# Two of three head groups of a graph-attention layer read their rows from SBUF instead of PSUM

## The diff under test

The spreads by TensorE remain for group 0 alone. For groups 1 and 2, SP writes the 8 rows of `r_full` into DRAM and reads them back with two DMAs that hand 4 rows each to all 128 partitions: one into `r_near` (arena, 8 KB a partition), one into `sm`. ACT copies the four chunks of the turned adjacency (`adjT`, bf16) into the four score banks as these come free (`bank_adj`), so DVE reads the row from SBUF and the adjacency from PSUM; before, it was the row from PSUM and the adjacency from SBUF. ACT's own maxima read the row from SBUF. The next graph's first scores wait for step 10's edges instead of for all but the last edge of step 11.

```diff
+        r_scratch = nc.dram_tensor("r_scratch", (NH1 - HG, N), F32).ap()
+        r_near = view(26, HG, N)
...
+        def spread_at(g, j):
+            return score[j][:] if g == 0 else r_near[:, j] if g == 1 else sm[:, j]
+
+        def adj_bank(c):
+            return score[(c + HG - 1) % HG][:]
...
+            def spread_rows(b):
+                if b > 0:
+                    for g in range(1, NG):
+                        sp.wait_ge(r_landed[g], 16 * b)
+                sp.wait_ge(rows_ready, 2 * b + 2)
+                settle(sp)
+                sp.dma_start(r_scratch, r_full[HG:NH1]).then_inc(r_stored, 16)
+                sp.wait_ge(r_stored, 16 * b + 16)
+                sp.wait_ge(rlo_ready, b + 1)
+                settle(sp)
+                sp.dma_start(r_near, r_scratch[0:HG].partition_broadcast(P)).then_inc(r_landed[1], 16)
+                sp.dma_start(sm[:], r_scratch[HG:2 * HG].partition_broadcast(P)).then_inc(r_landed[2], 16)
...
             def last_maxima(b, n):
...
+                if g > 0 and c == 0:
+                    act.wait_ge(r_landed[g], 16 * b + 16)
+                    settle(act)
...
-                nc.scalar.activation(t_ring[:, n % 2], score[HG - 1][:], ACT.Relu, bias=nqT[:, c, h:h + 1]
+                nc.scalar.activation(t_ring[:, n % 2], spread_at(g, HG - 1), ACT.Relu, bias=nqT[:, c, h:h + 1]
...
+            def bank_adj(b, c):
+                if c == 0:
+                    act.wait_ge(relu_ready, b * STEPS + TT)
+                    act.wait_ge(adj_turned, (b + 1) * 16 * TT)
+                    settle(act)
+                else:
+                    act.wait_ge(edge_ready, START + b * STEPS * (HG - 1) + (TT - 1) * (HG - 1) + c)
+                nc.scalar.activation(adj_bank(c), adjT[:, c], ACT.Copy).then_inc(adj_banked, 1)
...
                     last_maxima(b, n)
+                    if TT - 1 <= n < 2 * TT - 1:
+                        bank_adj(b, n - TT + 1)
...
+                    if g > 0 and c == 0 and j == 0:
+                        dve.wait_ge(r_landed[g], 16 * b + 16)
+                        settle(dve)
+                    if g == 1 and j == 0:
+                        dve.wait_ge(adj_banked, TT * b + c + 1)
...
-                    nc.vector.scalar_tensor_tensor(out=edge_at(n, j), in0=score[j][:],
-                                                   scalar=uqT[:, c, q:q + 1], in1=adjT[:, c],
+                    nc.vector.scalar_tensor_tensor(out=edge_at(n, j), in0=spread_at(g, j),
+                                                   scalar=uqT[:, c, q:q + 1],
+                                                   in1=adjT[:, c] if g == 0 else adj_bank(c),
...
-                        pe.wait_ge(edge_ready, START + g * STEPS * (HG - 1) - 1)
+                        pe.wait_ge(edge_ready, START + g * STEPS * (HG - 1) - (HG - 1))
                     else:
                         pe.wait_ge(edge_ready, START + g * STEPS * (HG - 1))
-                        pe.wait_ge(relu_ready, g * STEPS)
...
-                    if n in (1, 5):
-
-                        for j in SPREADS:
-                            spread(b, n // TT + 1, j)
```

More of the change, by code:

```diff
@@ L273, in build @@
         rlo_ready = sem("rlo_ready")
+        r_stored = sem("r_stored")
+        r_landed = [None, sem("r_landed1"), sem("r_landed2")]
+        adj_banked = sem("adj_banked")
         r_spread = sem("r_spread")
@@ L395, in turn @@
                 next_res(b)
+                spread_rows(b)
                 turn_adj(b + 1)
@@ L406, in _ @@
             turn(B - 2, False, False)
+            spread_rows(B - 1)
             store(B - 1)
@@ L622, in last_maxima @@
                 h = g * HG + HG - 1
-                if c == 0:
-                    act.wait_ge(r_spread, b * NH1 + g * HG + SPREADS.index(HG - 1) + 1)
+                if n == 0:
+                    act.wait_ge(r_spread, b * HG + SPREADS.index(HG - 1) + 1)
+                if g > 0 and c == 0:
+                    act.wait_ge(r_landed[g], 16 * b + 16)
+                    settle(act)
                 act.wait_ge(last_edge_ready, START + b * STEPS + max(n - 1, 0))
-                nc.scalar.activation(t_ring[:, n % 2], score[HG - 1][:], ACT.Relu, bias=nqT[:, c, h:h + 1]
+                nc.scalar.activation(t_ring[:, n % 2], spread_at(g, HG - 1), ACT.Relu, bias=nqT[:, c, h:h + 1]
                                      ).then_inc(relu_ready, 1)
@@ L829, in maxima @@
                         dve.wait_ge(exp_ready, g * NS)
+                        if n == 0 and not (isinstance(g, int) and g == 0):
+                            dve.wait_ge(edge_ready, START + g * STEPS * (HG - 1))
                     settle(dve)
@@ L873, in edges @@
                 for j in range(HG - 1):
-                    if c == 0:
-                        dve.wait_ge(r_spread, b * NH1 + g * HG + SPREADS.index(j) + 1)
+                    if n == 0:
+                        dve.wait_ge(r_spread, b * HG + SPREADS.index(j) + 1)
+                    if g > 0 and c == 0 and j == 0:
[3 more added lines that the diff above has]
+                        dve.wait_ge(adj_banked, TT * b + c + 1)
                     if j == 0 and n >= 3:
@@ L1231, in turn_feat, with spread @@
                 mark_full(ins, b, "tok", t)
[L1233 to L1243, removed]
+            def spread(b, j):
+                drained(pe, b, *(("tok", 3), ("tok", 0), ("tok", 1), ("uq", 0))[j])
+                nc.tensor.matmul(score[j][:], pick[:, j:j + 1].to_broadcast([P, P]), r_rows[:], start=True,
                                  stop=True).then_inc(r_spread, 1)
@@ L1337, in layer2 @@
                 for j in SPREADS:
-                    spread(b, 0, j)
+                    spread(b, j)
                 gate_product(b, 3)
```

## The computation

```python
h = jnp.einsum('bnd,ade->bane', feat_in, W)
th = jnp.tanh(h)
attn_src = jnp.einsum('bane,aeo->bano', th, w_src)
attn_dst = jnp.einsum('bane,aeo->bano', th, w_dst)
attn = attn_src + jnp.swapaxes(attn_dst, 2, 3)
attn = jnp.where(attn >= 0, attn, LEAKY_ALPHA * attn)
attn = jnp.where(mask, jnp.float32(-999.0), attn)
attn = jax.nn.softmax(attn, axis=-1)
feat_out = jnp.einsum('banm,bame->bane', attn, h) + b
```

## Baseline

| what | value |
|---|---|
| time, median of 3 runs | 1762.52 us (1761.73 to 1763.13) |
| time of the profiled execution | 1762.66 us |
| its span | 1760.9 us |
| TensorE busy | 1651.2 us (94%) |
| DVE busy | 1322.2 us (75%) |
| ACT busy | 1074.5 us (61%) |
| POOL busy | 1076.1 us (61%) |
| mean granted TensorE clock | 0.992 |
| DMA, mean over the span | 32 GB/s |

### Profiler output for the unedited kernel

The page is one execution under the profiler, slowest core; times in us unless marked ns, Lnnn a source line. Parts: engine busy times, 40 slices in busy tenths (PEclk is TensorE's granted clock), DMA queues, the critical chain, the costliest instruction groups (busy, mean ns, idle before and its releaser), DMA issues.

```text
span 1760.9 us, 34058 instructions
## 1 busy us (share of the span) xinstructions
PE 1651.2 (94%) x12272; PEld 1011.5 (57%) x12272; DVE 1322.2 (75%) x3129; ACT 1074.5 (61%) x2167; POOL 1076.1 (61%) x1351
## 2 busy tenths in 40 slices
PE   6899999999999999999999999999999999999986
PEld 5474655647465574655646556574655746556451
DVE  4678687786878778777786877868778686877857
ACT  3656566675666656566565666656566565666744
POOL 4457565674666756566575656746666475664745
PEclk9899999999999999999999999999999999999998
DMA  5000201001020110201002010110201102010000
GB/s 171 19 19 4 70 1 55 19 24 51 1 70 4 28 46 2 73 1 51 23 9 65 1 55 19 24 50 1 73 1 33 41 2 72 1 37 19 17 15 19
DMA packets 73062, 56.60 MB, mean 32 GB/s; under 512 B 37441, under 2 KB 72897, under 8 KB 72897
## 3 DMA queue, kind: packets, MB, share of 16 engines
q1 hardware_dynamic: 72896, 54.42, 10.6%
HBM read 33.44 MB, written 12.58 MB: 26 GB/s over the span
## 4 chain that ended last, share of the span: by engine, by line
PE 69%; DVE 16%; ACT 7%; issue 6%; POOL 2%; DMA 0%; DVEq 0%; POOLq 0%
PE work L1117 16%; PE score L1117 14%; PE acc L1268 7%; PE acc L1207 6%; PE acc L1262 5%; PE work L1190 5%; ACT arena L597 4%; PE score L1174 4%; PE work L1262 3%; PE score L1243 3%; DVE stats L786 2%; DVE xres L857 2%; DVE arena L879 2%; PE score L1132 2%; DVE arena L841 2%
## 5 line engine op out<-in xcount | busy, mean ns | idle before, releaser
L879 DVE SCALAR_TENSOR_TENSOR arena<-score,uqT,adjT 128x512 f32<-128x512 f32 x576 | 389.1, 743 | 41.4 <-PE score L1243 32.0
L439 POOL TENSOR_SCALAR arena<-arena,rinv 128x512 f32<-128x512 f32 x384 | 279.9, 744 | 171.0 <-DVE rinv L837 171.0
L597 ACT ACTIVATE arena<-sm,nmax 128x512 f32<-128x512 f32 x384 | 273.7, 715 | 142.4 <-DVE nmax L831 142.4
L476 POOL TENSOR_TENSOR arena<-arena,adjT 128x512 f32<-128x512 f32 x192 | 223.9, 1166 | 131.0 <-ACT arena L630 123.7
L831 DVE CUSTOM_DVE_ANT_0 sm<-score,mask 128x512 f32<-128x512 f32 x384 | 247.9, 686 | 66.8 <-PE score L1174 35.8
L1190 PEld LDWEIGHTS work<-ident_f,arena 64*128 64x128 f32 x3072 | 118.1, 139 | 166.8 <-issue 86.0
L446 POOL TENSOR_TENSOR rstd<-var,mhalf 128x1 f32<-128x1 f32 x128 | 68.7, 549 | 235.3 <-DVE var L795 235.3
L1207 PE MATMUL acc<-arena,v_tok 128*64 128x512 f32 x768 | 200.2, 615 | 0.4 <-ACT arena L603 0.4
L1268 PE MATMUL acc<-arena,u_den 128*3 128x512 f32 x1536 | 200.4, 592 | 0.0
L1190 PE MATMUL work<-ident_f,arena 64*128 64x64 f32 x3072 | 142.7, 229 | 47.7 <-ACT arena L603 30.0
L841 DVE COPY arena<-work 128x512 f32<-128x512 f32 x192 | 131.5, 685 | 71.7 <-PE work L1190 70.6
(11 more groups left out here) (168 smaller groups left out, 3899.3 us busy)
## 6 DMA issues: line engine op xcount, KB each, us to landing
x_in<-in_x SPq DMA_DIRECT2D x16, 768.0 KB, 4.5
xb<-in_x SPq DMA_DIRECT2D x16, 768.0 KB, 4.5
out_x<-xres SPq DMA_DIRECT2D x64, 192.0 KB, 1.9
adj_u<-in_adj SPq DMA_DIRECT2D x16, 256.0 KB, 3.2
adjT<-adj_b SPq DMA_TRANSPOSE x64, 2.5
arena<-in_wk SPq DMA_DIRECT2D x1, 576.0 KB, 5.9
arena<-in_wq SPq DMA_DIRECT2D x1, 576.0 KB, 6.9
arena<-in_wv SPq DMA_DIRECT2D x1, 576.0 KB, 8.3
```

Source lines behind the costliest of these rows:

```text
L439: nc.gpsimd.tensor_scalar(pr, pr, rinv[:, p, t, i:i + 1], 1.0, ALU.mult, ALU.mult).then_inc(probs_ready, 1)
L476: nc.gpsimd.tensor_tensor(edge_at(n, HG - 1), t_ring[:, n % 2], adjT[:, n % TT], ALU.mult).then_inc(last_edge_ready, 1)
L597: nc.scalar.activation(probs[p % 2 * 2 + i][:, t], sm[:, n % NSM], ACT.Exp, scale=-1.0, bias=nmax[:, p, t, i:i + 1], accum_out=rsum[:, p, ...
L879: nc.vector.scalar_tensor_tensor(out=edge_at(n, j), in0=score[j][:], scalar=uqT[:, c, q:q + 1], in1=adjT[:, c], op0=ALU.max, op1=ALU.mult) ...
```

## Measured

The edit saved 1.7% of the run time.

The changed kernel takes 1732.63 us (median of 4 runs, 1731.98 to 1732.88) against 1762.12 us before (median of 4): 29.5 us less, a ratio of 0.9832 with a 95% interval of 0.9815 to 0.9849.

The account below looks back on a forecast made before the run. The prediction took TensorE to bound the edge stage: 1.87 us less on the path in each of 16 graphs, about 30 us, with no gain added for DVE's lost wait or the earlier scores, giving 1733 us, range 1722 to 1752 us.

Parts of the forecast that it names:

- The main cause: Edge stage: TensorE bounds it; eight removed spreads, pieces of 0.94 and 0.93 us, save 1.87 us a graph, about 30 us.
- An edge costs the same with its operands exchanged: DVE's edges: exchanging the operands' places leaves the time the same; a similar existing operation takes 749 ns against 743.
- DVE does not become the limit: Edge stage: DVE loses 2 us a graph of waiting for spreads, finishing some 2 us earlier, about as much as TensorE gains.
- A late landing is mostly absorbed: Rows land 10 to 12 us after first spreads; group 1 is wanted at about 9 us, TensorE's first tile 4 us later.
- The earlier permission for the scores gives nothing by itself: Next graph's first scores: the earlier start allowed gains nothing by itself, as TensorE reaches them later than that.
- The slower outcome: Broadcasts at 576 KB in 8.3 us or worse; DVE and ACT stand 6 us at step 4; about 1805 us; slower 0.09.

## Looking back

### Why the prediction was right, and where its steps were off

**The main cause** is TensorE's queue in the edge stage, where DVE makes the edge tiles and TensorE's aggregates consume them. The change takes eight spreads a graph out of this queue (matmuls that copy a row to all partitions), 30.4 us of busy time in all, and the kernel became 29.5 us faster (1762.12 to 1732.63 us). With those matmuls alone put back, read by no one and waited for by no one, the kernel took 1761.22 us: 28.6 of the 29.5 us were gone again. The forecast was 1.87 us a graph; the stage became 1.80 us shorter in 15 graphs and 1.2 us in the last. That is some 28 us, so the mechanism carries the forecast, but that the total came so close to the forecast 30 us is in part luck: the start ahead of the first graph's spreads varies by 1 to 2 us among the profiled executions (117.0 to 119.3 us), ahead of the stage that the changes touch.

**An edge costs the same with its operands exchanged.** This was forecast, and it held. It was read from a similar operation of 749 ns, and measured: 741 and 742 ns with the row from SBUF and the adjacency from PSUM, against 743 ns before. This hangs on the copies of the adjacency. With these left out and both tensors in SBUF, the edges took 1219 and 1202 ns and the kernel 1871.81 us. The prediction priced the copies as a cost only (ACT's 0.6 us each, 0.58 measured); it did not say what they save.

**DVE does not become the limit.** The forecast was that DVE, free of its wait for the spreads, ends its edges about as much earlier as TensorE does. This held for the changed kernel: DVE still idles 2.05 us ahead of the next scores, 2.01 us before. But the wait that the forecast counted for DVE, 2 us a graph, was no cost of its own. With TensorE's work back and nothing waiting for it, DVE stood 43.0 us ahead of its edges for aggregates, against 41.4 us before, and the time was that of the kernel before. Nor is there much room beside TensorE. With the spreads gone and DVE made to wait again at steps 4 and 8 (the first steps of groups 1 and 2), the kernel took 1744.1 us, so 11.5 us of the gain was lost; with ACT made to wait there 1740.02 us, 7.4 us lost. DVE's wait in that run is some 0.7 us longer at each place than the old one was, so the old wait would cost less; how much, no run shows. TensorE's work alone (28.6 us) and DVE's wait alone (11.5 us) add up to more than the whole gain of 29.5 us: beside the work, the wait was hidden.

**A late landing is mostly absorbed.** This step looks too generous, though no run delayed the landing itself. The prediction gave 4 us of room behind the moment when DVE wants the rows. The nearest run is the one in which DVE waits at steps 4 and 8: DVE's idle time ahead of the edges was 38.6 us, against 15.4 us, and of these 23.2 us the kernel paid 11.5, about half. What the room of 4 us left out is that the lateness is carried on: in that run's chain of waits, late edges hold up TensorE's aggregates of steps 5 and 10, and DVE's second wait stands behind its own first delay. The step did no harm because the landing itself was mis-sized the other way: 10 to 12 us from the first spreads were estimated, and the second broadcast was down about 7.1 us after them (857.1 against 849.97 us), the first after 4.6 us, with 4.0 us to spare before ACT asks for it. The store had already begun 1.45 us ahead of the first spreads (848.52 us).

**The earlier permission for the scores gives nothing by itself.** This was forecast, and it held. The old permission lets TensorE begin the next graph's first scores only behind all but the last edge, and with it alone put back the kernel took 1734.54 us, which its interval (0.9823 to 0.9856 of before) does not tell from the changed kernel's (0.9815 to 0.9849); the stage itself was as long (28.81 against 28.83 us).

**The slower outcome** was broadcasts at the rate of a start-up load (576 KB in 8.3 us), with edges that end some 3 us later, about 1805 us (3 us in each of 16 graphs would give 1810). It did not come: the first broadcast of 1 MB landed in 4.7 us by the median, the second in 6.8. From 843 to 884 us the store and the two broadcasts are the only transfers that the kernel issues, while at the start six loads of 576 KB land 6.1 to 10.2 us after their issue; that these slow each other is likely, but not shown.

### What to carry to other kernels

When one engine fills a stage from end to end, work taken off it is worth its length in the chain of waits, and putting that work back unread shows whether this is the cause; but look how much room the next engine has, since what an engine's work costs and what another's wait for it costs are not added. A wait that the profile ends with one engine can be followed by another just as long when the first is taken away. Copies that a DMA can make, such as one row on all partitions, need no matmul if the landing comes ahead of the first use. And before an operand of DVE moves from PSUM to SBUF, look what the other operand is and what POOL does at the time.

### What the runs showed of the hardware that was not expected

DVE operations with two tensors in SBUF and POOL's operations slow each other. With the edges of groups 1 and 2 reading both tensors from SBUF, POOL's mask (128x512) took 953 ns on average, and 618 ns in the changed kernel; its bias addition (128x384) 1414 ns against 1009 ns; such an edge between 736 and 1697 ns, and 741 to 742 ns on average in the changed kernel. The Trainium skill, "GPSIMD Engine Reference", section "Specifications", names this: GpSimd's SBUF interfaces are shared with VectorE, with contention against instructions that have two SBUF inputs. The runs agree, and show its price here: the kernel took 1871.81 us, 139 us more than the 1732.63 us with the adjacency in PSUM.

The two broadcasts, each reading its 8 KB once for every one of the 128 partitions, kept the DMA engines busy all the time from 851 to 855 us (share 1.00) and moved 383 GB/s in that time. The windows of the changed kernel (us, then busy us of PE, PEld, DVE, ACT and POOL, granted clock, DMA share, GB/s) show that matmuls went on beside it:

```profile
851.00:855.00 4.00, 4.00 (x30) 3.12 (x33) 4.00 (x7) 2.89 (x6) 2.98 (x3) 1.00 1.00 383
855.00:859.00 4.00, 4.00 (x34) 1.67 (x27) 4.00 (x7) 3.94 (x8) 3.81 (x5) 1.00 0.35 145
```

TensorE and DVE were busy for all 4 us of either window, at a granted clock of 1.00, and the edges of group 0 made in this time took 742 ns as everywhere.
